# A fused GNN and MoE network on one core: an LSTM's cell update as one prefix scan, its PE fillers thinned, its tail rewritten

**Profile.** One profiled execution on the slowest core, in us unless ns is written; L12 is line 12 of the kernel. 1 busy time (PEld: TensorE's weight loads), 2 busy tenths in 40 slices (PEclk: granted clock), 3 DMA queues, 4 the chain that ended last, 5 costly groups with the idle time before them and its releaser, 6 DMA issues. The chain is left out here.

```text
span 5651.4 us, 91736 instructions
## 1 busy us (share of the span) xinstructions
PE 5326.9 (94%) x31154; PEld 4249.8 (75%) x31154; DVE 2521.0 (45%) x9324; ACT 2032.5 (36%) x5306; POOL 281.8 (5%) x396
## 2 busy tenths in 40 slices
PE   8899987889999799999999879998999998999999
PEld 5688855667777699999999747776555556888888
DVE  3455477775555322222222464443333434555555
ACT  1244344443333223333223345554333433333332
POOL 1000001100000100000000000000111110000000
PEclk9999999999999799999899889998665868999999
DMA  4000000000000000000000000000000000000000
GB/s 129 1 0 0 1 0 1 0 0 0 0 0 0 1 2 2 2 2 2 2 2 2 1 1 0 0 0 1 1 0 0 0 0 1 6 4 6 4 6 6
DMA packets 31686, 25.42 MB, mean 4 GB/s; under 512 B 4250, under 2 KB 28882, under 8 KB 30932
## 3 DMA queue, kind: packets, MB, share of 16 engines
q1 hardware_dynamic: 30052, 20.94, 1.2%
q10 hardware_dynamic: 1392, 1.38, 0.1%
HBM read 18.12 MB, written 4.19 MB: 4 GB/s over the span
## 5 line engine op out<-in xcount | busy, mean ns | idle before, releaser
L704 PEld LDWEIGHTS psum<-r_L_W,m_hF 128*128 128x128 f32 (+1 forms) x6144 | 760.6, 191 | 110.0 <-issue 45.9
L704 PE MATMUL psum<-r_L_W,m_hF 128*128 128x128 f32 (+1 forms) x6144 | 772.4, 275 | 12.3 <-ACT m_hF L765 12.3
L1501 PE MATMUL psum<-r_W_ihT,l_zeros 128*128 128x128 f32 x5152 | 714.5, 288 | 0.0
L1501 PEld LDWEIGHTS psum<-r_W_ihT,l_zeros 128*128 128x128 f32 x5152 | 642.5, 199 | 30.0 <-issue 2.0
L1508 PE MATMUL psum<-l_seq,r_W_hhT 128*128 (+1 forms) x4096 | 520.9, 260 | 10.7 <-issue 10.7
L1508 PEld LDWEIGHTS psum<-l_seq,r_W_hhT 128*128 128x128 f32 x4096 | 516.1, 198 | 12.1 <-issue 11.8
L1550 DVE TENSOR_TENSOR l_prods<-l_sig_if,l_gc 128x32 f32<-128x32 f32 x512 | 98.8, 193 | 817.3 <-ACT l_gc L1531 817.3
L862 DVE SCALAR_TENSOR_TENSOR m_acc<-psum,m_c,m_acc 128x128 f32<-128x128 f32 x1344 | 378.5, 345 | 175.5 <-PE psum L704 169.1
L193 PE MATMUL psum<-m_z_high,m_W_high 128*128 128x512 f32 (+1 forms) x1024 | 436.3, 426 | 15.2 <-DVE m_W_low L831 15.1
L760 ACT ACTIVATE m_gate<-psum 128x512 f32<-128x512 f32 (+1 forms) x384 | 228.8, 596 | 597.6 <-PE psum L193 596.0
L809 DVE TENSOR_TENSOR m_hF<-psum,m_gate 128x512 f32<-128x512 f32 (+1 forms) x384 | 263.0, 689 | 389.0 <-ACT m_gate L760 385.2
(11 more groups left out here) (260 smaller groups left out, 8175.5 us busy)
## 6 DMA issues: line engine op xcount, KB each, us to landing
r_X<-in_x SPq DMA_DIRECT2D x16, 256.0 KB, 4.3
out_x<-r_X SPq DMA_DIRECT2D x16, 256.0 KB, 2.2
r_L_W<-in_L_w1T SPq DMA_DIRECT2D x1, 1364.0 KB
r_L_W<-in_L_w3T SPq DMA_DIRECT2D x1, 1364.0 KB
r_adj_t<-in_adj_t ACTq DMA_DIRECT2D x1, 1024.0 KB, 6.0
r_L_W<-in_L_w2T SPq DMA_DIRECT2D x8, 128.0 KB
r_WihT<-in_WihT SPq DMA_DIRECT2D x1, 1024.0 KB
r_WhhT<-in_WhhT SPq DMA_DIRECT2D x1, 1024.0 KB
```

The costliest lines, as they stand in the source:

```text
L704: ins = pe.matmul(Y[e % 2][:, t * P:(t + 1) * P], hF[e % 2 * C + j][0:size, t * P:(t + 1) * P], w["W2"][0:size, e, j, :], start=(j == 0), ...
L1501: pe.matmul(G[:, par, s // 8, s % 8 // 2 * P:(s % 8 // 2 + 1) * P], zeros[:, :], res["W_ihT"][:, 0:P], start=False, stop=False, skip_group ...
```

**Starting point.**

| what | value |
|---|---|
| median of 3 runs | 5652.14 us (5647.69 to 5683.85) |
| span of the profiled execution | 5651.4 us |
| its recurrent steps | about 1922 to 3197 us |
| its LSTM tail | about 3197 to 3305 us |
| PE busy | 5326.9 us (94%) |
| DVE busy | 2521.0 us (45%) |
| ACT busy | 2032.5 us (36%) |

**Computes.**

```python
def step(carry, xp):
    h, c = carry
    gates = xp + h @ W_hh.T
    i, f, g, o = jnp.split(gates, 4, axis=-1)
    c = jax.nn.sigmoid(f) * c + jax.nn.sigmoid(i) * jnp.tanh(g)
    h = jax.nn.sigmoid(o) * jnp.tanh(c)
    return ((h, c), h)
...
logits = jnp.einsum('bth,lh->btl', lstm_out, W_lin) + b_lin
g = jax.lax.stop_gradient(jnp.argmax(logits, axis=-1).astype(lstm_out.dtype))[..., None]
w = g * lstm_out
inc = jnp.cumsum(w, axis=1)
prefix = inc - w
suffix = inc[:, -1:, :] - inc
return 2.0 * lstm_out + prefix * fw_att + suffix * bw_att
...
x = x + _L2_ffn_ref(_layernorm(x, axis=-1), ...)
```

**Patch.** In the recurrent step the two products and the sum become a product f*c, which waits for the sigmoids only, and one `tensor_tensor_scan` over 32 interleaved elements a row: state = zero_g * state + pairs, where zero_g holds (0, tanh g) and pairs (sigmoid i, f*c). The gate i and f sigmoids are therefore written, and c read, at a stride of two elements. On PE the bias of a gate becomes one matmul of 512 columns once in eight steps, with 1 filler; a step with an input piece has 3 fillers, any other 4. The 16 fillers ahead of the first step go. The tail takes the logit difference with one matmul in place of two, and forms 2h - fw*w + sums in PSUM by twelve 128x128 matmuls against scaled identities, in place of four transposes; DVE has five operations a sequence (with a one-column one) before the sum into x, in place of six, and works one sequence ahead.

```diff
-FILLERS = 5
+FILLERS = 4
...
@@ -1456,15 +1456,16 @@
         with Stage(nc) as inner:
             sb2 = lambda n, s: inner.enter_context(nc.sbuf_tensor("l_" + n, s, F32))
             sem = lambda n: inner.sem("l_" + n)
-            ones = sb2("ones", [1, PIECE * B])
+            ones = sb2("ones", [1, N])
             b_sum = sb2("b_sum", [1, 4 * D])
             zeros = sb2("zeros", [P, P])
-            sig_if, gc = sb2("sig_if", [P, 2, B]), sb2("gc", [P, 2, B])
-            prods, sig_o, tanh_c = sb2("prods", [P, 2, B]), sb2("sig_o", [P, B]), sb2("tanh_c", [P, B])
+            pairs, zero_g, cells = sb2("pairs", [P, 2, B, 2]), sb2("zero_g", [P, B, 2]), sb2("cells", [P, B, 2])
+            sig_o, tanh_c = sb2("sig_o", [P, B]), sb2("tanh_c", [P, B])
+            sig_if, fc_part, c_now = pairs[:, :, :, 0], pairs[:, 0, :, 1], cells[:, :, 1]
             started = sem("started")
             i_f_ready, g_ready, o_ready = sem("i_f_ready"), sem("g_ready"), sem("o_ready")
-            if_g_done, tanh_c_done = sem("if_g_done"), sem("tanh_c_done")
-            prods_done, c_done, h_done = sem("prods_done"), sem("c_done"), sem("h_done")
+            if_done, g_done, tanh_c_done = sem("if_done"), sem("g_done"), sem("tanh_c_done")
+            fc_done, c_done, h_done = sem("fc_done"), sem("c_done"), sem("h_done")
...
             with nc.Block() as block:
                 @block.tensor
                 def _(pe):
-                    def piece(t, n, par):
-                        gate, k, kind = n // 8, n % 8 // 2, n % 2
-                        o = G[:, par, gate, k * P:(k + 1) * P]
+                    def bias(gate, par):
+                        pe.matmul(G[:, par, gate, :], b_sum[0:1, gate * D:(gate + 1) * D], ones[0:1, :],
+                                  start=True, stop=False, skip_group_check=True)
+                    def piece(t, gate, k, par):
                         cols = slice(gate * D, (gate + 1) * D)
-                        if kind == 0:
-                            pe.matmul(o, b_sum[0:1, cols], ones[0:1, :], start=(k == 0), stop=False,
-                                      skip_group_check=True)
-                        else:
-                            pe.matmul(o, res["W_ihT"][:, cols], seq[:, bass.ds(t + k * PIECE + 1, PIECE), :],
-                                      start=False, stop=False, skip_group_check=True)
-                    def fill(n, s, par):
-                        for _ in range(n):
-                            pe.matmul(G[:, par, s // 8, s % 8 // 2 * P:(s % 8 // 2 + 1) * P],
+                        pe.matmul(G[:, par, gate, k * P:(k + 1) * P], res["W_ihT"][:, cols],
+                                  seq[:, bass.ds(t + k * PIECE + 1, PIECE), :],
+                                  start=False, stop=False, skip_group_check=True)
+                    def fill(n, gate, par):
+                        for i in range(n):
+                            pe.matmul(G[:, par, gate, i % 4 * P:(i % 4 + 1) * P],
                                       zeros[:, :], res["W_ihT"][:, 0:P], start=False, stop=False,
                                       skip_group_check=True)
@@ -1511,14 +1510,22 @@
                                             start=False, stop=True, skip_group_check=True)
                             if ready is not None:
                                 ins.then_inc(ready, 1)
-                        if more:
-                            piece(t - s + CHUNK, s, 1 - par)
-                        fill(FILLERS, s, 1 - par)
-                    pe.wait_ge(started, 4)
-                    for n in range(32):
-                        piece(0, n, 0)
-                    fill(16, 31, 0)
+                        gate, k = s // 8, s % 8 - 1
+                        if more and k < 0:
+                            bias(gate, 1 - par)
+                            fill(1, gate, 1 - par)
+                        elif more and k < CHUNK // PIECE:
+                            piece(t - s + CHUNK, gate, k, 1 - par)
+                            fill(FILLERS - 1, gate, 1 - par)
+                        else:
+                            fill(FILLERS, gate, 1 - par)
+                    pe.wait_ge(started, 5)
+                    for gate in range(4):
+                        bias(gate, 0)
+                    for k in range(CHUNK // PIECE):
+                        for gate in range(4):
+                            piece(0, gate, k, 0)
                     chunks(pe, step)
...
@@ -1526,19 +1533,20 @@
                     def step(t, s, par, more):
                         cols = slice(s * B, (s + 1) * B)
                         a.wait_ge(i_f_ready, t + 1)
-                        a.activation(sig_if[:, :, :], G[:, par, 0:2, cols], ACT.Sigmoid)
+                        a.activation(sig_if, G[:, par, 0:2, cols], ACT.Sigmoid).then_inc(if_done, 1)
                         a.wait_ge(g_ready, t + 1)
-                        a.activation(gc[:, 0, :], G[:, par, 2, cols], ACT.Tanh).then_inc(if_g_done, 1)
+                        a.activation(zero_g[:, :, 1], G[:, par, 2, cols], ACT.Tanh).then_inc(g_done, 1)
                         a.wait_ge(o_ready, t + 1)
                         a.activation(sig_o[:, :], G[:, par, 3, cols], ACT.Sigmoid)
                         a.wait_ge(c_done, t + 2)
-                        a.activation(tanh_c[:, :], gc[:, 1, :], ACT.Tanh).then_inc(tanh_c_done, 1)
+                        a.activation(tanh_c[:, :], c_now, ACT.Tanh).then_inc(tanh_c_done, 1)
                     chunks(a, step)
                 @block.vector
                 def _(v):
                     v.memset(seq[:, 0, :], 0.0).then_inc(h_done, 1)
-                    v.memset(gc[:, 1, :], 0.0).then_inc(c_done, 1)
+                    v.memset(cells[:, :, :], 0.0).then_inc(c_done, 1)
+                    v.memset(zero_g[:, :, :], 0.0).then_inc(started, 1)
                     v.memset(ones[:, :], 1.0).then_inc(started, 1)
                     v.memset(zeros[:, :], 0.0).then_inc(started, 1)
                     v.tensor_tensor(b_sum[:, :], res["b_ih"][:, :], res["b_hh"][:, :], ALU.add)\
@@ -1546,12 +1554,14 @@
                     def step(t, s, par, more):
                         v.wait_ge(c_done, t + 1)
-                        v.wait_ge(if_g_done, t + 1)
-                        v.tensor_tensor(prods[:, :, :], sig_if[:, :, :], gc[:, :, :], ALU.mult)\
-                            .then_inc(prods_done, 1)
-                        v.wait_ge(prods_done, t + 1)
-                        v.tensor_tensor(gc[:, 1, :], prods[:, 0, :], prods[:, 1, :], ALU.add)\
-                            .then_inc(c_done, 1)
+                        v.wait_ge(if_done, t + 1)
+                        v.tensor_tensor(fc_part, pairs[:, 1, :, 0], c_now, ALU.mult).then_inc(fc_done, 1)
+                        v.wait_ge(fc_done, t + 1)
+                        v.wait_ge(g_done, t + 1)
+                        v.tensor_tensor_scan(cells[:, :, :].rearrange("p b k -> p (b k)"),
+                                             zero_g[:, :, :].rearrange("p b k -> p (b k)"),
...
@@ -1561,37 +1571,45 @@
         with Stage(nc) as inner:
             sb2 = lambda n, s: inner.enter_context(nc.sbuf_tensor("l_" + n, s, F32))
             c2 = lambda n, **k: Count(inner, nc, "l_" + n, **k)
-            wrep, ones = sb2("wrep", [P, 2, P]), sb2("ones_n", [P, N])
-            hc, h2 = res["front_zF"], [z[:, :, :].rearrange("p t d -> p (t d)") for z in res["front_z"]]
-            l0 = [sb2(f"l0{i}", [P, N]) for i in range(2)]
-            g, w, inc, pre = (sb2(n, [P, N]) for n in ("g", "w", "inc", "pre"))
-            suf = g
-            oF = [sb2(f"oF{i}", [P, N]) for i in range(2)]
-            rep = c2("rep", per=1)
-            hc_ready, logits_ready, l0_ready = c2("hc_ready"), c2("logits_ready"), c2("l0_ready")
-            ch = Chain(inner, nc, "l_sums", 5)
-            oF_ready, oF_turned, x_done = c2("oF_ready", credit=1), c2("oF_turned"), c2("x_done", credit=1)
-            LG = [[bank(0), bank(1)], [bank(2), bank(3)]]
-            OT = [bank(4), bank(5)]
+            wdif, ones = sb2("wdif", [P, P]), sb2("ones_n", [P, N])
+            wd, bd, fb = sb2("wd", [P, 1]), sb2("bd", [P, 1]), sb2("fb", [P, 1])
+            two_i, neg_fw = sb2("two_i", [P, P]), sb2("neg_fw", [P, P])
+            hc = [sb2(f"hc{i}", [P, N]) for i in range(2)]
+            w = [sb2(f"w{i}", [P, N]) for i in range(2)]
+            inc = [sb2(f"inc{i}", [P, N]) for i in range(2)]
+            sums = [sb2(f"sums{i}", [P, N]) for i in range(2)]
+            rest = [sb2(f"rest{i}", [P, 1]) for i in range(2)]
+            rep, setup = c2("rep"), inner.sem("l_tail_setup")
+            hc_ready, logits_ready = c2("hc_ready"), c2("logits_ready")
+            w_ready, inc_ready, rest_ready = c2("w_ready"), c2("inc_ready"), c2("rest_ready")
+            sums_ready = c2("sums_ready")
+            turned, x_done = c2("turned", credit=2), c2("x_done", credit=2)
```

(93 more changed lines are left out.)

**Estimate beforehand.** PE's queue paced the recurrent steps before; after the change the dependent chain would, at 2.12 us a step. Steps minus 135, opening minus 10, tail minus 15: 5652 - 160 = 5492 us, range 5445 to 5590.

**Outcome.** New time over old: 1.085, so slower.

The changed kernel took 6128.2 us in the median of 4 runs (6116.37 to 6161.04), against 5649.91 us for the kernel before in its 4 runs: a ratio of 1.085, 95% interval 1.080 to 1.090, so 8.5% slower. The forecast was 5492 us, in a range of 5445 to 5590 us. In some executions of a kernel the granted clock is lower and the time some per cent longer; medians are over all executions, ratios compare the faster ones alone.

The account below looks back on a forecast made before the run.

Parts of the forecast that it names:

- 135 us shorter: 512 recurrent steps: 1140 us in place of 1275, from 512 x 2.12 = 1085, plus 5 and 50.
- 5 us for the wide bias: Recurrent steps: 5 us added to the loop for the steps with a 512-column bias.
- the cost of the slow clock at 50 us: Recurrent steps: 50 us added to the loop for stretches at a slow clock.
- the strongest way to a slower kernel: Recurrent loop: idle PE loses full clock; half the steps slow, loop about 1490 us, 5850 in all; slower by over 1% 0.07.
- the dependent chain would take over at 2.12 us: Recurrent step: PE holds only 1.84 us, so the chain from gate loads to next loads sets 2.12 us.
- What a slow step costs: Recurrent step at 1.2 GHz: four units and the gates take 3.7 us.
- The early f*c product: LSTM cell: gains nothing alone, since tanh g arrives at the same time.
- the add folded into the scan: LSTM cell: named as the gain, with the fillers gone from the queue's front; scan to tanh of c 0.25 us.
- minus 10 us: Opening of 31.5 us before the steps: loses fillers and bias pieces, saving 10 us.
- minus 15 us: Tail, 6.9 us a sequence: 5.0 at full clock, 8.2 at half, taken as 6 at clock 0.72; saves 15 us.

**Why the prediction was wrong.**

**The main cause.** The kernel became 8.5% slower because TensorE ran at 1.2 GHz through nearly all of the 512 recurrent steps: the granted clock went from 0.96 to 0.50 and the steps from 1275.7 to 1808.3 us, where the forecast had them 135 us shorter. What brings it is the lesser matmul work that a step holds beside its gates: four units of 128 columns (zero matmuls called fillers, or input pieces) where there were five fillers and a piece. With 6 fillers in place of 4 the changed kernel kept a clock of 0.90 and took 5625.2 us, the same as before (1.0015, 0.997 to 1.006). With PE's old program for the steps (and its opening) around the new cell and tail it kept 0.97 and took 5598.9 us. The old kernel with one filler less and nothing else changed fell to 0.50 and took 6438.2 us, 14.2% more.

**The second hand in it: the bias matmul on one row.** The forecast had 5 us for the wide bias and nothing for its effect on the clock. With 6 fillers the clock fell 28 times behind the wide one-row bias; with that matmul on 128 rows, 127 of them zero, those falls were gone, the clock was 0.97 and the kernel took 5504.5 us, 2.2% less than the kernel before. With 5 fillers the one-row form decides: 6307.9 us with it, 5598.2 us without. With 4 it does not: the change as made with its bias on 128 rows took 6099.0 us, still 8.2% more. So four units are too few here by themselves, and with the one-row bias even five are. Why the chip's grant answers to the number of rows stays open.

**That the clock would hold.** This is the step that failed. The forecast put the cost of the slow clock at 50 us over the 512 steps, about what the kernel before lost to it, and gave no reason why the clock should hold with fewer fillers; the runs showed 0.50 from within the second step on. A slow clock on most of the loop stood in it as the strongest way to a slower kernel, tied to PE's being idle for some 13% of a step, with 3.7 us a slow step and half of the steps slow, 5850 us in all; the chance given to a slower kernel of any kind was 7%. The mechanism of that rival is what happened, only that practically all steps were slow, not half. Idle time did not tell it: at the low clock PE's records leave no gap to speak of (1795.9 of 1808.3 us), and the clock did not return. The Trainium skill's page "TensorE: Matmul & The Clock Gate", section "What's actually happening", says that the default state is throttled and that activity releases it. The trace agrees in that the clock was 0.52 over the opening of 14.7 us and 1.00 when the first step ran. If activity is read as the busy time of a profile, it does not agree: PE was busy for 99% of the 1808 us at 0.50.

**That the dependent chain would take over at 2.12 us.** The size was right. The changed kernel with 4 fillers and its bias on 128 rows ran its first dozen steps at full clock, waiting for h, at 2.10 us a step, and its parts lie within 0.02 us of the forecast's. It failed only in that the clock which this needs was gone after some 26 us of steps. With 5 fillers and the bias on 128 rows the steps took 2.10 us up to the first end of the 64-step loop body. At each end PE stood still twice for about 2 us, and the clock then stayed low for 68 to 130 us in the profiled execution, the slowest of ten, before steps of 2.10 us came back.

**What a slow step costs.** It was put at 3.7 us, from four units and the gates doubled; 3.41 us was measured beside an input piece, 3.53 us as the mean (1808.3 / 512). It has two parts. With no fillers at all the clock was 0.50 too, the loop 1447.4 us and the kernel 5771.1 us. So the change as made pays about 361 us (1808.3 - 1447.4) for fillers that stand before the gates and buy no clock. The other part, about 372 us (1447.4 less 512 x 2.10 = 1075), is what the low clock does to the chain itself, 2.71 in place of 2.10 us a step, and to the 60 steps with a wide bias; the 1075 us is an estimate from the 2.10 us, since no run kept that pace throughout.

**The early f*c product and the scan.** The forecast gave the early product no gain and all of it to the add folded into the scan, 0.15 us by its terms (2.12 us against 2.27 with the old cell's). That is borne out in size: from the first sigmoid to tanh of c the new cell took 0.77 us at full clock, the old one 0.94, and tanh of c started 0.26 us behind the scan's start, against an estimate of 0.25. The early product alone was not run. With PE's old program around them, cell and tail together gave 0.996 of before (0.991 to 1.0005), so the cell was not the cause and, behind a full queue, hardly a gain.

**Opening and tail.** The opening was put at minus 10 us and gave minus 15. Putting its 16 fillers back alone left the kernel at 6142.6 us and a clock of 0.50, so it was not a missing warm-up. The tail was put at minus 15 us, with a loop of copy, logits and twelve matmuls of 5.0 us at full clock, and 6 at the mixed clock of 0.72 that the old tail had; it took the 6. The sum at full clock was right to 0.03 us (5.03), and the tail gave minus 35. With twelve matmuls in place of four transposes PE is busy 64.2 of 86.5 us and the clock 0.95; that the added matmuls brought it is likely, but no run tests it alone. Taking the old clock over was the error there too, in the other direction.

**What to carry to other kernels.**

Where fillers hold TensorE's clock in a loop bound by a chain of small steps, one more or less can decide the clock of the whole loop: here four cost 8.5%, six nothing, and no fillers at all were 6% faster than four. Price a change of such a loop at both clocks, and before fillers or pieces go, run the old kernel with one filler less: here that one-line run lost 14%, and showed by itself that the clock was near its edge. PE's busy share in the profile does not tell it. Where the clock is at stake, try a bias matmul on all rows, filled up with zeros: with 6 fillers that took the kernel from 5625 to 5504 us.

**What the runs showed of the hardware.**

- The clock can stay at 1.2 GHz with PE's records covering 99% of 1808 us.
- With 6 fillers, a matmul of 512 columns on one row was followed by a fall of the clock 28 times out of 60, the same matmul on 128 rows, 127 of them zero, never.
- How fast the clock came back went with the work in a step. After the pauses at the end of the loop body it took 7 to 17 us with 6 fillers and 68 to 130 us with 5 (bias on 128 rows in both; the second figure is of the slowest of ten executions, about 50 us an end is the estimate for the fastest). With the one-row bias and 5 fillers it did not come back within 2003 us.
- The kernel before loses its clock at every end of its loop body too, for 3 to 31 us at a time in its profiled execution. Around one of them PE stands still for 2 us and pays for it over 27.

```profile
2074.00:2076.00 2.00, 0.15 (x2) 0.00 (x0) 0.00 (x0) 0.00 (x0) 0.00 (x0) 1.00 0.03 8
2076.00:2080.00 4.00, 3.78 (x17) 3.53 (x18) 0.54 (x3) 0.78 (x4) 0.00 (x0) 0.56 0.03 8
2080.00:2090.00 10.00, 10.00 (x47) 9.74 (x47) 1.08 (x6) 1.56 (x8) 0.00 (x0) 0.50 0.01 2
```
